# The residual base of an attention projection, added on TensorE instead of VectorE

**Profile.** The page is one execution under the profiler, slowest core; times in us unless marked ns, Lnnn a source line. Parts: engine busy times, 40 slices in busy tenths (PEclk is TensorE's granted clock), DMA queues, the critical chain, the costliest instruction groups (busy, mean ns, idle before and its releaser), DMA issues.

```text
span 111.4 us, 2509 instructions; the slowest of 8 cores (109.8 to 111.4 us)
## 1 busy us (share of the span) xinstructions
PE 94.0 (84%) x1004; PEld 73.2 (66%) x1004; DVE 81.2 (73%) x174; ACT 67.6 (61%) x95; POOL 50.3 (45%) x48
## 2 busy tenths in 40 slices
PE   0197888889769999999999899988999979899920
PEld 0197433538448979697888878887848429789810
DVE  0256669799569879797989999788365763956962
ACT  4036855474993849598795959899106935852400
POOL 3145895000785174839487685270031222723520
PEclk9999999999995899999999999999999999999995
DMA  2989999830000000000000000000000000000001
GB/s 35 246 246 266 317 346 293 224 108 6 0 0 0 3 6 0 6 0 3 0 6 0 6 0 0 6 0 0 6 0 0 0 0 0 0 6 0 3 6 47
DMA packets 3180, 6.10 MB, mean 55 GB/s; under 512 B 352, under 2 KB 1120, under 8 KB 3168
## 3 DMA queue, kind: packets, MB, share of 16 engines
q1 hardware_dynamic: 2880, 5.77, 17.9%
q10 hardware_dynamic: 288, 0.16, 0.9%
HBM read 5.80 MB, written 0.13 MB: 53 GB/s over the span
## 4 chain that ended last, share of the span: by engine, by line
PE 55%; DVE 20%; ACT 7%; issue 6%; POOL 4%; DMA 4%; POOLq 1%; DVEq 0%; ACTq 0%
PE ps L340 10%; PE ps L235 5%; PE ps L416 5%; PE ps L300 5%; DMA given<-in_given 4%; PE ps L281 3%; DVE neg L822 3%; PE ps L362 3%; PE ps L326 3%; PE ps L363 3%; PE ps L364 3%; DVE val L850 3%; PE ps L515 2%; PE ps L509 2%; POOL plo L742 2%
## 5 line engine op out<-in xcount | busy, mean ns | idle before, releaser
L742 POOL TENSOR_TENSOR plo<-p,phi 128x1024 f16<-128x1024 f32 x14 | 30.0, 2141 | 26.4 <-ACT phi L634 24.2
L822 DVE TENSOR_REDUCE neg<-ps 128x2 fp32r<-128x1024 f32 x16 | 19.6, 1224 | 2.6 <-PE ps L303 2.2
L626 ACT ACTIVATE p<-ps 128x1024 f32<-128x1024 f32 x16 | 16.2, 1020 | 7.9 <-PE ps L340 7.9
L634 ACT ACTIVATE phi<-p 128x1024 f16<-128x1024 f32 x15 | 15.9, 1057 | 1.1
L362 PE MATMUL ps<-val,phi 128*128 128x65 f16 x112 | 12.1, 196 | 0.1
L363 PE MATMUL ps<-val,phi 128*128 128x64 f16 x112 | 12.0, 196 | 0.0
L364 PE MATMUL ps<-val,plo 128*128 128x65 f16 x112 | 11.9, 194 | 0.0
L362 PEld LDWEIGHTS ps<-val,phi 128*128 128x128 f16 x112 | 10.5, 98 | 0.7 <-issue 0.3
L363 PEld LDWEIGHTS ps<-val,phi 128*128 128x128 f16 x112 | 10.5, 99 | 0.1
L364 PEld LDWEIGHTS ps<-val,plo 128*128 128x128 f16 x112 | 10.5, 100 | 0.0
L416 PE MATMUL ps<-given 128*128 128x128 f32 x31 | 6.0, 365 | 5.1 <-DMA given<-in_given 5.1
(11 more groups left out here) (170 smaller groups left out, 238.6 us busy)
## 6 DMA issues: line engine op xcount, KB each, us to landing
wf<-in_wf SPq DMA_DIRECT2D x11, 256.0 KB, 9.6
wqk<-in_wk SPq DMA_DIRECT2D x1, 512.0 KB, 6.3
wqk<-in_wq SPq DMA_DIRECT2D x1, 512.0 KB, 7.2
wv<-in_wv SPq DMA_DIRECT2D x1, 512.0 KB, 8.4
wo<-in_wo SPq DMA_DIRECT2D x1, 512.0 KB, 13.5
x<-in_x SPq DMA_DIRECT2D x1, 256.0 KB, 4.1
rows<-in_rows SPq DMA_DIRECT2D x1, 192.0 KB, 9.8
w1m<-in_w1m SPq DMA_DIRECT2D x1, 128.0 KB, 11.9
```

Source lines behind the costliest of these rows:

```text
L626: act.activation(p32[g][:].rearrange("p h t n -> p (h t n)"), ps[:, ST + 2 * g:ST + 2 * g + 2, :].rearrange("p b n -> p (b n)"), ACT.Exp, ...
L634: act.activation(phi[j % 2][:, g].rearrange("p h t n -> p (h t n)"), p32[g][:].rearrange("p h t n -> p (h t n)"), ACT.Copy).then_inc(s["ph ...
L742: pool.tensor_tensor(plo[j % 2][:, g], p32[g][:], phi[j % 2][:, g], ALU.subtract).then_inc(s["plo_pool"], 1)
L822: dve.tensor_reduce(neg[j % 2][:, t, :].rearrange("p (h w) -> p h w", h=2)[:, :, 0], ps[:, SC:SC + 2, :], AX, ALU.max, negate=True).then_i ...
```

**Old kernel.**

| | before |
|---|---|
| median of 3 runs | 113.05 us (112.68 to 113.26) |
| the profiled execution's own time | 113.35 us |
| span of its slowest core (core 1) | 111.4 us (all cores: 109.8 to 111.4) |
| busy in the span: TensorE (PE) | 94.0 us, 84% |
| VectorE (DVE) | 81.2 us, 73% |
| ScalarE (ACT) | 67.6 us, 61% |
| GpSimd (POOL) | 50.3 us, 45% |
| chain that ended last, by engine | PE 55%, DVE 20%, ACT 7%, issue 6%, POOL 4%, DMA 4% |

**Computes.**

```python
def block(x):                                    # (4, 512, 128)
    xn = layernorm(x)
    q, k, v = (ln(xn, s, b) @ W + bias for each of q, k, v)   # 16 heads of 64
    p = softmax((q @ k.T) / sqrt(128) + mask)
    att = p @ v
    h = att @ Wo + bo + xn
    y = ln(h, lnm_s, lnm_b)
    x = x + layernorm(gelu(y @ W1 + b1) @ W2 + b2 + h)
    f = silu(z @ w1) * (z @ w2)                  # z = layernorm(x), ternary weights, scales left out
    f = gelu(gelu(f @ h1) @ h2) @ w3
    return x + layernorm(f)
```

**Modification.** The residual base is added by two identity products, with xb as the moving operand, at the head of the projection; they open the accumulation. VectorE's addition and its semaphore go, and the norm of h reads its statistics, and y its input, straight from the PSUM bank. hb2 is made by VectorE behind y, also from the bank, instead of by GpSimd. xb is made at the end of VectorE's step LAST - 2 instead of step LAST. The projection of pair 4 moves ahead of the last attention transpose. The transposes of y and z2 go to bank PV instead of the projection's bank.

```diff
-TURN = PROJECT = KQ
+TURN, PROJECT = PV, KQ
...
-        hid, blk = (zv[:].rearrange("p (n t d) -> p n t d", n=2, t=QT)[:, n] for n in range(2))
+        blk = zv[:, QT * D:2 * QT * D].rearrange("p (t d) -> p t d", t=QT)
...
                 def project(pairs):
                     for j in pairs:
-                        if j == 0:
-                            pe.wait_ge(s["kl_made"], PAIRS)
-                            pe.wait_ge(s["ql_made"], PAIRS)
                         pe.wait_ge(s["att_made"], j + 1)
                         for t in range(QT):
                             ins = pe.matmul(ps[:, PROJECT, tile(t)], attT[:, j, tile(t)], wo[:, j, :],
-                                            start=j == 0 and t == 0, stop=j == PAIRS - 1 and t == QT - 1)
+                                            start=False, stop=j == PAIRS - 1 and t == QT - 1)
                     return ins
+                def add_base():
+                    pe.wait_ge(s["xb_made"], 1)
+                    pe.wait_ge(s["kl_made"], PAIRS)
+                    pe.wait_ge(s["ql_made"], PAIRS)
+                    for t in range(QT):
+                        pe.matmul(ps[:, PROJECT, tile(t)], ident[:], xb[:, t, :], start=t == 0, stop=False)
...
                 pe.wait_ge(s["wo_in"], 16)
+                add_base()
                 project(range(2))
                 last_values(0)
                 last_values(1)
                 turn_att(LAST - 1)
-                project(range(2, 4))
+                project(range(2, 5))
                 turn_att(LAST)
-                project(range(4, PAIRS)).then_inc(s["h_out"], 1)
+                project(range(5, PAIRS)).then_inc(s["h_out"], 1)
...
                 root("h")
-                pool.wait_ge(s["y_made"], 1)
-                pool.tensor_tensor(hb2[:], hid[:], row("b2").unsqueeze(1).to_broadcast([P, QT, D]), ALU.add)\
-                    .then_inc(s["hb2_made"], 1)
                 root("a")
...
-                    if i == LAST:
+                    if i == LAST - 2:
                         dve.wait_ge(s["rows_in"], 16)
                         for t in range(QT):
                             ins = dve.tensor_scalar(xb[:, t, :], x[:, t, :], mv[:, t, 0:1], ry[:, KT + t:KT + t + 1],
...
-                dve.wait_ge(s["xb_made"], 1)
                 dve.wait_ge(s["h_out"], 1)
-                dve.tensor_tensor(hid[:], ps[:, PROJECT, 0:QT * D].rearrange("p (t d) -> p t d", t=QT), xb[:], ALU.add).then_inc(s["h_made"], 1)
-                dve.wait_ge(s["h_made"], 1)
+                hid = ps[:, PROJECT, 0:QT * D].rearrange("p (t d) -> p t d", t=QT)
                 norm("h", hid, y).then_inc(s["y_made"], 1)
+                dve.tensor_tensor(hb2[:], hid, row("b2").unsqueeze(1).to_broadcast([P, QT, D]), ALU.add).then_inc(s["hb2_made"], 1)
                 done(low_halves(PAIRS))
```

More of the change, by code:

```diff
@@ L169, in build @@
                  "sc_out max_twice max_made max_turned shift_made st_out exp_made phi_made phi_dve plo_pool plo_dve pv_out recip_made norm_made att_turned att_made "
-                 "wfh_made xb_made steps h_out h_made hb2_made y_made y_turned yT_made m1_out m1_made m2_out lo_sized lo_turned lo_known a_made "
+                 "wfh_made xb_made steps h_out hb2_made y_made y_turned yT_made m1_out m1_made m2_out lo_sized lo_turned lo_known a_made "
                  "x1_made z2_made z2_turned z2_hi z2_lo z2_joined gate_out up_out silu_made gated f_hi f_lo_pool f_lo_dve "
```

**Outcome.** Slower: a run takes 3.0% more time than it did.

The changed kernel takes 116.22 us (115.92 to 117.29) against 113.04 us of the kernel before on the same chip: ratio 1.030, 95% interval 1.0268 to 1.0333. It is slower by 3.2 us; 113.55 was forecast, with 114.15 as the upper end. The profiled execution took 117.2 us, with spans of 112.5 to 114.9 us (before: 109.8 to 111.4) and mean granted TensorE clocks of 0.953 to 0.978 (before: 0.973 to 0.994).

A forecast was written before the change was run, and what follows sets the result against it. TensorE, nearly gapless with VectorE just ahead, was taken to bound the main loop, and a chain of small steps the end. 113.05 + 0.9 delay - 0.5 gain = 113.45, plus about 0.1 for GpSimd: 113.55 us, range 112.9 to 114.15.

The forecast's parts named there:

- The identity products are free: Main loop: the two identity products fall into a wait for GpSimd, so no time was charged for them.
- hb2 has time to spare: Tail: making hb2 on VectorE was claimed to have time to spare, so no time was charged for it.
- the shorter tail gains 0.5 us: Past the loop: 0.2 us from the dropped addition plus 0.29 from projecting pair 4 earlier, about 0.5 us gained.
- 0.29, the hole in the row of the matmuls: Last attention transpose: TensorE idled 0.29 us; two products of 0.24 us each overfill it, so the gain is 0.29.
- The 0.2: Tail: of about 0.46 us for the residual base's addition with its semaphore, only about 0.2 us is saved.
- the 13 warming products: Norm in the tail: these products, unchanged in number, fill TensorE up to the transposes of y, which waited 0.21 us.
- the full 0.46 of the addition: Tail chain: adding the residual base takes 0.42 us, about 0.46 with its semaphore; only part of it counts.
- The base's 1.05 us of work: VectorE, ahead of the last pair's maximum: two scalings of 0.59 us and an addition of about 0.45, 1.05 together.
- The named way to the other side: Last pair: ScalarE's exponentials or the low halves, not TensorE, set the time; the delay is absorbed, leaving 112.55 us.
- The delay is 0.9 us: Last pair: the maximum that began at 64.46 us starts at about 65.4, some 0.9 us late, all reaching the end.
- GpSimd's subtraction adds about 0.1: Base's new place: GpSimd's subtraction slows VectorE there, about 0.1 us more.

**Why the change is slower, and where the prediction failed.**

The main cause: VectorE's addition of bo to the residual base, moved two steps of VectorE's loop earlier (the base is the normalised x plus bo), began while GpSimd subtracted, and stood still until GpSimd was done, so that 0.43 us became 2.23. Together with the base's other work this brought the first row maximum of the last pair of heads 2.56 us late. TensorE waited 2.54 us for it, and its granted clock fell from 1.0 to 0.5 for several microseconds. Three runs give the sum (the kernel before took 112.9 to 113.2 us beside them). With the base made by GpSimd, early, and all else as changed, the kernel took 111.97 us: the rest of the change gains about 1.1 us. With the base at the changed place and TensorE's gap filled with 10 extra products, so that the clock stayed at 1.0, it took 114.50: the delay costs 114.50 - 111.97 = 2.5 us. With the gap left empty, the changed kernel itself, 116.22: the fallen clock costs another 1.7 us. The intervals of these runs reach 0.4 to 1.1 us to either side, so the parts of the sum are no sharper than that. The traces give the same parts: from the normalising of pair 4 to that of the last pair the kernel before took 13.65 us, with the gap filled it was 16.20, and with the gap left empty 17.3 to 18.7 on the eight cores. The move alone, in the kernel before, took 117.68 us.

Point by point:

- *The identity products are free, hb2 has time to spare, and the shorter tail gains 0.5 us.* Right in kind, too small in size. The identity products cost nothing that shows: with the base made by GpSimd the stretch that holds them took 13.64 us, against 13.65 before; and hb2 was ready at 87.01 us in the changed kernel's trace, 1.57 us ahead of its first use. From the last attention transpose to VectorE's first step on h the time fell from 2.33 to 1.83 us: projecting pair 4 earlier gained 0.50, its full length, where 0.29, the hole in the row of the matmuls, was taken as the limit; the row of the weight loads showed 0.48 us idle there. From there to the transposes of y it fell from 2.91 to 2.60: 0.31 instead of 0.2. The 0.2 rested on the 13 warming products filling TensorE up to these transposes, and that did not hold: the transposes still waited 0.31 us for y. What kept the full 0.46 of the addition from counting was that making y from the PSUM bank took 0.73 us instead of 0.60.
- *The base's 1.05 us of work now stand ahead of the last pair's first maximum, and TensorE takes all of that delay to the end.* Right. With the gap filled the maximum came 2.58 us late and the last normalising 2.55, so all of the delay arrived there. The named way to the other side, that the delay is absorbed, did not happen.
- *The delay is 0.9 us, and GpSimd's subtraction adds about 0.1 by slowing VectorE.* This step failed. GpSimd did not slow the addition, it held it to the end of its own instruction: the addition took 2.23 us, ended 0.28 us behind GpSimd's subtraction, and the delay was 2.56 us. Without that wait the delay was 0.74 us, when one operand came from a PSUM bank, so the 0.9 itself was near. The trace of the kernel before showed the wait twice on its slowest core: a copy of 0.17 us that took 1.22 and ended within 0.02 us of GpSimd's subtraction, and a subtraction of 1.23 us that took 1.76.
- *TensorE's products keep their speed behind the late maximum; no term stands for the clock.* This failed too. Behind a gap of 2.54 us the granted clock was 0.5, which is 1.7 us of the time. The kernel before had shown this as well: behind a gap of 1.18 us on its slowest core the granted clock was 0.50 from 34 to 36 us, and on three more of its eight cores it fell at the same place.

That the wait hangs on where the operands lie was tested directly. With one operand of the addition read from a PSUM bank, at the same place and of the same size, it took 0.42 us beside a running GpSimd subtraction. The time was still 115.70 us, since VectorE, still 0.74 us late, carried its next SBUF-to-SBUF instruction, the 0.17 us copy of the maxima, into GpSimd's next subtraction, where it took 1.93. In the kernel before that copy ended 0.32 us ahead of GpSimd's start. So here even the bare delay did not cost only its own length. What the change would cost with no such wait at all is not shown: where GpSimd's two subtractions were replaced by memsets (115.49 us), a memset held up one of the base's scalings instead.

The Trainium skill, "SBUF — State Buffer", section "Who interferes with whom", states that a VectorE instruction with two SBUF inputs contends with a GpSimd instruction that reads SBUF, and that contention for the ports the two share is an exclusive lock. The same section states that copies, casts and scalings can contend as well when their operands meet certain conditions. This case's traces agree: 2.23 us against 0.42 with an operand in PSUM, 1.93 us instead of 0.17 for the copy, and 1.39 us instead of 0.60 for the two scalings beside a memset of 0.95 us. By that rule the addition's wait, though not the fall of the clock, could have been read ahead of the run: at its old place it began 0.62 us behind the start of the scalings, so at its new place it would have begun at 64.31 + 0.62 = 64.93 us, 0.33 us into a GpSimd subtraction of 2.15 us that began at 64.60 in the kernel before.

**What to carry to other kernels.**

Before moving an instruction of VectorE that reads and writes SBUF, lay GpSimd's rows beside its new place, and beside the places of what it pushes back; an instruction of 0.17 us took 1.93 there. An instruction in the trace that is much longer than its twin of the same form is the sign to look for. If a delay opens a gap on TensorE, price the products behind the gap at the lower clock too, and give small preparatory work to an engine that is idle long before it is needed: that turned this change from 3% slower to 1% faster.

**What the runs showed of the hardware.**

- Three instructions that waited ended in the same way, 0.15 us short of their own length behind GpSimd's end: the addition 0.28 us (0.43 alone), the copy of the maxima 0.02 (0.17 alone), the subtraction 1.08 (1.23 alone).
- Which VectorE instructions waited for GpSimd: additions and subtractions with both inputs in SBUF, the copy and the scalings from SBUF to SBUF. Which did not: an addition with one input in PSUM (0.42 us) and the reductions over SBUF (0.67 us at 67.42 in the changed kernel, beside a subtraction that began at 67.31).
- The clock fell on each of the eight cores of the changed kernel, after a gap of 2.53 or 2.54 us, but not on all cores after shorter ones. With one operand in PSUM the gap was 1.73 to 1.75 us on every core: the clock fell on six (spans of 112.9 to 113.8 us) and stayed at 1.00 on two (112.0 and 112.1 us), in one and the same execution. In the kernel before after a gap of 1.17 to 1.19 us it fell on four cores of eight. As the slowest of eight cores sets the time, a gap after which only some cores fall can still cost the whole program.
